# Graph attention layer: one 1024-column copy of a step's transposed exponentials in place of two of 512

**Trace summary.** How to read it: one execution, slowest core, us unless ns; L and a number is a source line. 1 busy time by engine, 2 the same in 40 slices (tenths; PEclk the granted TensorE clock), 3 DMA queues, 4 the chain that set the end, 5 groups by cost and what they waited for, 6 DMA issues and landing times. The chain is left out here.

```text
span 1564.2 us, 28123 instructions
## 1 busy us (share of the span) xinstructions
PE 1433.5 (92%) x9396; PEld 1096.3 (70%) x9396; DVE 1059.2 (68%) x2145; ACT 928.9 (59%) x1682; POOL 268.6 (17%) x406
## 2 busy tenths in 40 slices
PE   5999999979999999999499644999999999999997
PEld 4888888868888888888387432666666666666664
DVE  5988899833242333421677863888988898888896
ACT  3666666642141231411334865988888898888896
POOL 2244344310010000100540021011111111111112
PEclk9999999989999999999799765999999999999999
DMA  7000000000000000000000003322222323131310
GB/s 218 1 1 1 0 0 0 0 25 1 1 0 0 0 0 0 0 0 0 13 1 0 0 0 74 82 68 62 63 65 63 71 53 82 43 89 35 88 39 15
DMA packets 39940, 48.98 MB, mean 31 GB/s; under 512 B 8480, under 2 KB 26272, under 8 KB 39840
## 3 DMA queue, kind: packets, MB, share of 16 engines
q1 hardware_dynamic: 39456, 46.89, 12.3%
q10 hardware_dynamic: 384, 0.79, 0.2%
HBM read 9.90 MB, written 4.19 MB: 9 GB/s over the span
## 5 line engine op out<-in xcount | busy, mean ns | idle before, releaser
L1576 DVE CUSTOM_DVE_ANT_0 l_e_s<-l_pS,keep_neg_a 128x1024 f32<-128x1024 f32 x256 | 312.2, 1220 | 29.9 <-PE l_pS L1455 22.9
L1524 ACT ACTIVATE l_e_s<-l_e_s,l_rmin 128x1024 f32<-128x1024 f32 x256 | 296.2, 1157 | 18.6 <-DVE l_rmin L1576 17.9
L1438 PEld LDWEIGHTS l_pE<-keep_ident,l_e_s 128*128 128x128 f32 x2048 | 220.6, 141 | 108.4 <-issue 103.2
L1438 PE MATMUL l_pE<-keep_ident,l_e_s 128*128 128x128 f32 x2048 | 280.1, 280 | 7.1 <-issue 5.3
L679 PE MATMUL l_ps<-graph_a2t,l_n_hi 128*128 128x512 f32 x512 | 201.3, 393 | 4.4 <-DVE l_n_lo L802 4.4
L679 PE MATMUL l_ps<-graph_a2t,l_n_lo 128*128 128x512 f32 x512 | 200.5, 392 | 0.0
L1455 PE MATMUL l_pS<-l_k,l_q 128*128 128x512 f32 x512 | 192.7, 458 | 7.8 <-DMA l_q<-l_lo_s 7.8
L1532 ACT COPY l_et<-l_pE 128x512 f32<-128x512 f32 x256 | 149.8, 585 | 36.1 <-PE l_pE L1438 33.2
L1469 PE MATMUL l_pV<-l_et,l_v_n 128*32 128x256 f32 x2048 | 155.7, 389 | 0.0
L1585 DVE COPY l_et<-l_pE 128x512 f32<-128x512 f32 x192 | 132.3, 689 | 25.2 <-PE l_pE L1438 23.9
L140 POOL TENSOR_TENSOR l_ln_ve<-l_ln_mv,l_ln_consts 128x2 f32<-128x2 f32 x64 | 12.9, 202 | 691.1 <-DVE l_ln_mv L127 691.1
(11 more groups left out here) (225 smaller groups left out, 2582.6 us busy)
## 6 DMA issues: line engine op xcount, KB each, us to landing
l_q<-l_hi_s SPq DMA_DIRECT2D x128, 64.0 KB, 2.0
l_q<-l_lo_s SPq DMA_DIRECT2D x124, 64.0 KB, 2.0
l_k<-l_hi_s SPq DMA_DIRECT2D x56, 128.0 KB, 2.4
l_k<-l_lo_s SPq DMA_DIRECT2D x56, 128.0 KB, 2.5
keep_x_all<-in_x SPq DMA_DIRECT2D x8, 512.0 KB, 7.1
l_a_f<-in_adj SPq DMA_DIRECT2D x8, 512.0 KB, 10.1
out_x<-l_y SPq DMA_DIRECT2D x32, 128.0 KB, 1.8
l_k<-l_k SPq DMA_DIRECT2D x12, 128.0 KB, 2.8
```

Of the source, the lines that this page charges most:

```text
L1438: last = nc.tensor.transpose(pE[k][:, j * P:(j + 1) * P], e_s[:, st % 4, (4 * k + j) * P:(4 * k + j + 1) * P], keep.ident[:])
L1524: nc.scalar.activation(e_s[:, st % 4, :], e_s[:, st % 4, :], ACT.Exp, bias=rmin[:, st:st + 1], scale=-1.0, accum_out=rsum[:, st // 8, st % ...
L1576: nc.vector.tensor_tensor_reduce(out=e_s[:, st % 4, :], in0=pS[st % 2][:].rearrange("p a b -> p (a b)"), in1=keep.neg_a[:, 2 * ib + i2, :] ...
```

**Starting point.**

| what | value |
|---|---|
| three executions | 1572.59, 1573.17, 1579.14 us; median 1573.17 us |
| span of the profiled execution, first to last instruction | 1564.2 us |
| last layer's transposes, first to last | 975.5 to 1551.5 us |
| TensorE busy in these 576.0 us | 566.57 us |
| VectorE busy in them | 499.17 us |
| ScalarE busy in them | 499.45 us |
| granted TensorE clock in them | 1.00 of full speed |
| ScalarE exponential of one step (1024 columns), mean | 1157 ns |

**Task.**

```python
qkv = h @ W                                  # split into q, k, v of 4 heads
mask = jnp.where(adj == 0, -jnp.inf, 0.0)
scores = jnp.einsum('bhid,bhjd->bhij', q, k) / np.sqrt(HEAD_DIM) + mask
attn = jax.nn.softmax(scores, axis=-1)
out = jnp.einsum('bhij,bhjd->bhid', attn, v)
# x = layernorm(x + out)
```

**Modification.** The two tensors pE[0] and pE[1] become one tensor of two banks, with one pair of semaphores (et_ps, et_done) in place of two. TensorE waits once, for the copy of the whole step before, then does all eight transposes and signals once. One engine then copies all 1024 columns of the step: VectorE in steps 1, 4 and 7 of eight, ScalarE in the five others. Before, ScalarE copied the first bank of every step and, in one step of four, the second as well; VectorE copied the second in three of four.

```diff
@@ -1279,7 +1279,7 @@
     PREP = {10: (X, 0), 11: (X, 1), 12: (K, 0), 13: (K, 1), 20: (Q, 0), 21: (Q, 1), 22: (V, 0), 23: (V, 1)}
     ORDER = list(PREP.values())
     NP = len(ORDER)
-    BOTH = range(1, STEPS, 4)
+    BY_VECTOR = (1, 4, 7)
     ATTEND = {0: [0], 1: [1], 2: [2, 3], 3: [4], 4: [5], 5: [6], 6: [7]}
     LOADS = 16 * 4 * NH
     with ExitStack() as ctx:
@@ -1298,17 +1298,17 @@
         y = m.sb("y", [P, 2, 2, C])
         norm = RowNorm(m, 2)
         pS = [m.ps(f"pS{k}", [P, HALVES, BANK]) for k in range(2)]
-        pE = [m.ps(f"pE{k}", [P, BANK]) for k in range(2)]
+        pE = m.ps("pE", [P, 2, BANK])
         pV = m.ps("pV", [P, PW])
         p_prep = m.ps("p_prep", [P, BANK])
 
-        START = [p_prep[:], pS[0][:, 0, :], pS[0][:, 1, :], pS[1][:, 0, :], pS[1][:, 1, :], pE[0][:], pE[1][:], p_prep[:]]
+        START = [p_prep[:], pS[0][:, 0, :], pS[0][:, 1, :], pS[1][:, 0, :], pS[1][:, 1, :], pE[:, 0, :], pE[:, 1, :], p_prep[:]]
         s = {n: m.sem(n) for n in (
             "passed", "sp_passed", "x_cur", "x_ps", "x_left", "hi_done", "first0", "first1", "first2", "first3", "k_in", "q_in0", "q_in1",
-            "s_ps", "l_done", "e_done", "et_ps0", "et_ps1", "et_done0", "et_done1", "v_ps", "oT_done", "o_ps",
+            "s_ps", "l_done", "e_done", "et_ps", "et_done", "v_ps", "oT_done", "o_ps",
             "rinv0", "rinv1", "scaled", "turned_left", "y_done", "out_done0", "out_done1")}
 
-        CREDIT = {"l_done": 2, "et_ps1": 4, "et_done0": 1, "et_done1": 1, "v_ps": 2, "x_cur": 1, "oT_done": 1, "o_ps": 2, "x_left": 1,
+        CREDIT = {"l_done": 2, "et_ps": 4, "et_done": 1, "v_ps": 2, "x_cur": 1, "oT_done": 1, "o_ps": 2, "x_left": 1,
                   "out_done0": 16, "out_done1": 16}
         block = ctx.enter_context(nc.Block())
 
@@ -1432,12 +1432,10 @@
 
             def turn(b, par, st):
                 pe.wait_ge(s["e_done"], b * STEPS + st + 1)
-                for k in range(2):
-                    free(pe, f"et_done{k}", b * STEPS + st)
-                    for j in range(4):
-                        last = nc.tensor.transpose(pE[k][:, j * P:(j + 1) * P], e_s[:, st % 4, (4 * k + j) * P:(4 * k + j + 1) * P],
-                                                   keep.ident[:])
-                    last.then_inc(s[f"et_ps{k}"], 1)
+                free(pe, "et_done", b * STEPS + st)
+                for j in range(NT):
+                    last = nc.tensor.transpose(pE[:, j // 4, (j % 4) * P:(j % 4 + 1) * P], e_s[:, st % 4, j * P:(j + 1) * P], keep.ident[:])
+                last.then_inc(s["et_ps"], 1)
 
             def scores(b, par, st):
                 ib, h, i2 = st // 8, st % 8 // 2, st % 2
@@ -1459,8 +1457,7 @@
             def attend(b, par, ib, tiles):
 
                 if 0 in tiles:
-                    done(pe, "et_done0", b * STEPS + 8 * ib + 8)
-                    done(pe, "et_done1", b * STEPS + 8 * ib + 8)
+                    done(pe, "et_done", b * STEPS + 8 * ib + 8)
                     if ib == 0:
                         done(pe, "x_left", b * NP + ORDER.index((V, 1)) + 1)
                     free(pe, "oT_done", b * PAIRS + ib)
@@ -1528,13 +1525,10 @@
                 ib, h, i2 = st // 8, st % 8 // 2, st % 2
                 if st % 8 == 0:
                     free(act, "v_ps", b * PAIRS + ib)
-                done(act, "et_ps0", b * STEPS + st + 1)
-                nc.scalar.copy(et[ib % 2][:, h, 0:4, i2 * P:(i2 + 1) * P], pE[0][:].rearrange("p (j i) -> p j i", i=P))\
-                    .then_inc(s["et_done0"], 1)
-                if st in BOTH:
-                    done(act, "et_ps1", b * STEPS + st + 1)
-                    nc.scalar.copy(et[ib % 2][:, h, 4:8, i2 * P:(i2 + 1) * P], pE[1][:].rearrange("p (j i) -> p j i", i=P))\
-                        .then_inc(s["et_done1"], 1)
+                if st % 8 not in BY_VECTOR:
+                    done(act, "et_ps", b * STEPS + st + 1)
+                    nc.scalar.copy(et[ib % 2][:, h, :, i2 * P:(i2 + 1) * P], pE[:].rearrange("p a (j i) -> p (a j) i", i=P))\
+                        .then_inc(s["et_done"], 1)
 
             def copy_sum(b, par, ib):
                 done(act, "v_ps", b * PAIRS + ib + 1)
@@ -1571,7 +1565,7 @@
             def row_min(b, par, st):
                 ib, i2 = st // 8, st % 2
                 done(dve, "s_ps", b * STEPS + st + 1)
-                free(dve, "et_ps1", b * STEPS + st)
+                free(dve, "et_ps", b * STEPS + st)
                 dve.sem_inc(s["passed"], 1)
                 nc.vector.tensor_tensor_reduce(out=e_s[:, st % 4, :], in0=pS[st % 2][:].rearrange("p a b -> p (a b)"),
                                                in1=keep.neg_a[:, 2 * ib + i2, :], scale=1.0, scalar=3e38, op0=ALU.add, op1=ALU.min,
@@ -1579,11 +1573,11 @@
 
             def evacuate(b, par, st):
                 ib, h, i2 = st // 8, st % 8 // 2, st % 2
-                if st % 8 == 0:
+                if st % 8 == BY_VECTOR[0]:
                     free(dve, "v_ps", b * PAIRS + ib)
-                done(dve, "et_ps1", b * STEPS + st + 1)
-                nc.vector.tensor_copy(et[ib % 2][:, h, 4:8, i2 * P:(i2 + 1) * P], pE[1][:].rearrange("p (j i) -> p j i", i=P))\
-                    .then_inc(s["et_done1"], 1)
+                done(dve, "et_ps", b * STEPS + st + 1)
+                nc.vector.tensor_copy(et[ib % 2][:, h, :, i2 * P:(i2 + 1) * P], pE[:].rearrange("p a (j i) -> p (a j) i", i=P))\
+                    .then_inc(s["et_done"], 1)
 
             def finish(b, par, v):
                 n, slot = b * PAIRS + v, v % 2
@@ -1613,7 +1607,7 @@
             def step(at, st):
                 if ahead := at(st + 2):
                     row_min(*ahead)
-                if st not in BOTH and (now := at(st)):
+                if st % 8 in BY_VECTOR and (now := at(st)):
                     evacuate(*now)
                 if (behind := at(st - 10)) and behind[2] % 8 == 7:
                     finish(behind[0], behind[1], behind[2] // 8)
```

**Predicted.** TensorE, busy 566.6 of 576 us in the last layer, sets the pace, and the joint copy lies on its path. Step growth of 8.1 us per graph, 65 us over eight, gives 1573 + 65 = 1638 us, range 1612 to 1660 us.

**After the run.** The kernel now needs 3.6% more time.

The changed kernel takes 1631.01 us (median of four, 1629.92 to 1631.84) against 1574.26 us for the kernel before: a ratio of 1.0364, 95% interval 1.034 to 1.0388. It is slower by about 57 us. The spans of the two profiled executions differ by a little more, 63.9 us, because the one of before was short: its span is 1564.2 us, while seven later executions of the same kernel have spans of 1567.7 to 1572.8 us.

A forecast was written before the change was run, and what follows sets the result against it.

The forecast's parts named there:

- ordinary step: Last layer: steps follow each other after 2.06 us; forecast to grow by 0.22 us behind ScalarE copies, 0.44 us behind VectorE.
- the last step of eight: Last layer: it has no attention product, takes 1.43 us, and grows by about 1.07 us as VectorE copies there.
- The floors: Shortest step in the last layer, transposes plus copy plus handover: about 2.28 us behind ScalarE copies, 2.50 us behind VectorE.
- The sum: Growth of the last layer's steps added up: 8.1 us per graph, 65 us for eight graphs, giving 1638 us.
- its one occurrence with preparation: The last of eight steps where the next graph is prepared: about 0.5 us of growth per graph was put down.
- Step 3 of eight: Last layer, behind a ScalarE copy: forecast to grow 3 x 0.22 us per graph, 0.66 us.
- step 2: Third of each eight steps in the last layer, counted from 0: forecast growth 0 us per graph.
- Steps 5 and 6: Last layer, behind ScalarE copies: forecast to grow 5 x 0.22 us per graph together, 1.10 us.
- The way to the other side: TensorE's queue absorbs the wait and saved instruction costs show, about 5 us: 1568 us; faster by over 0.5% got 0.02.
- The saving: A fixed instruction cost removed on VectorE and ScalarE, neither of which sets the pace; about 5 us if it showed.

**Why the prediction was right in size and direction, and which terms missed.**

**Main cause.** Transposes, copy and transposes of the next step became one loop. The change made the copy of a step's 1024 columns start only when all eight transposes are done, and the next transposes start only when that whole copy has ended (the joint handover of both banks). In the trace of the changed kernel the copy starts 1.10 us after the transposes have begun, and the next transposes start 0.14 us after it ends: a step that VectorE copies lasts 1.10 + 1.23 + 0.14 = 2.47 us and one that ScalarE copies 1.10 + 1.01 + 0.14 = 2.25 us, where TensorE's own work takes 2.06 us in an ordinary step and 1.42 us in the last step of eight. With the banks handed over one by one, the same engines in the same steps copied the same columns in 1579.6 us, against 1631.0 us with the joint handover and 1571.7 us for the kernel before: 8 us go with giving both banks to one engine, 51 us with the joint handover around that engine's copy. The width of the copies is not what cost it: with two copies of 512 columns in place of one and the joint handover kept, the kernel took 1636.2 us in one execution, and that kernel differs from the one of 1579.6 us only in the handover and in holding the two banks as one tensor. The idle time ahead of the transposes fits: it went from 7.1 to 64.3 us.

**Neither half does it alone.** With the joint handover but two 512-column copies on two engines at the same time the kernel took 1593.15 us, 21 us above the kernel before: 1.11 + 0.69 + 0.14 = 1.94 us fits under 2.06 us. The growth was in the last step of eight (1.42 to 1.94 us) and in the step before it, in which VectorE's copy waits its turn behind VectorE's other work, 1.6 us per graph in each; that kernel also gave VectorE one copy more in eight steps, so 21 us is an upper bound for the joint handover. With one engine for both banks but separate handovers it was 8 us. Together they make the copy long and exposed.

**The floors.** The prediction said that no step can be shorter than 2.28 us behind a ScalarE copy and 2.50 us behind a VectorE copy; such steps last 2.26 and 2.48 us. The copy lengths came from neighbours in the profile, 512 and 256 columns on ScalarE and another 1024-column read on VectorE: about 1.0 and 1.22 us forecast, 1.01 and 1.23 us measured. 512 more columns cost ScalarE 1.010 - 0.587 = 0.423 us, 0.83 ns each. The Trainium skill, "ScalarE: Activation LUTs", section "Step-by-step: what each stage is for", gives 0.833 ns per element whatever the function; this trace agrees.

**The sum.** 8.1 us per graph was forecast, 7.46 us was measured; 1638 us against 1631 us. The last step of eight carried 3.71 us of it in the forecast and 3.38 us in the trace; its one occurrence with preparation grew by 0.21 us, not by the 0.5 us that was put down without a working. Two other terms missed, in opposite directions. That they partly cancel, so that the sum came out closer than its terms, is luck:

- Step 3 of eight grew by 0.98 us per graph, not 0.66 us. The prediction took each step as the longer of TensorE's own work and the loop with the copy starting 1.1 us into it, and left out what stands ahead of the copy in its engine's queue. VectorE finishes a pair's output behind its copy in step 1; that delays the next row minimum, and so the exponential that stands ahead of ScalarE's copy. The timeline of the changed kernel:

```profile
1221.29 0.19 DVE L1585 RECIPROCAL l_rinv<-l_rsum 128x8 f32<-128x8 f32 x1
...
1222.65 0.42 DVE L1600 TENSOR_TENSOR l_y<-l_y,keep_x_all 128x256 f32<-128x256 f32 x1 [0.17 <-DVE l_y L1594]
...
1222.99 1.22 DVE L1570 CUSTOM_DVE_ANT_0 l_e_s<-l_pS,keep_neg_a 128x1024 f32<-128x1024 f32 x1
...
1223.98 1.09 PE L1437 MATMUL l_pE<-keep_ident,l_e_s 128*128 128x128 f32 x8
...
1224.25 1.15 ACT L1521 ACTIVATE l_e_s<-l_e_s,l_rmin 128x1024 f32<-128x1024 f32 x1 [0.62 <-DVE l_rmin L1570]
...
1225.40 0.99 ACT L1530 COPY l_et<-l_pE 128x1024 f32<-128x1024 f32 x1
```

 ScalarE sat idle 0.62 us for the row minimum, and its copy started 1.42 us after the transposes had begun at 1223.98, not 1.10 us. With the same VectorE copies but bank-by-bank handover step 3 grew by 0.31 us per graph, and step 2 by 0.26 us. So a part of step 3's growth, and probably the 0.23 us by which step 2 grew here where none was forecast, come with the new split of the copies between the engines and not with the joint handover. The same omission spoiled a forecast made for another placement: with VectorE's copies moved to steps 0, 2 and 5 of eight 1623 us was expected, and 1633.1 us measured. The finishing work then stood ahead of a VectorE copy, which started up to 1.5 us after its transposes.

- Steps 5 and 6 grew by 0.36 us per graph together, not 1.1 us. One of the four steps 5, in which q of the next graph is prepared, lasted 3.58 us before and 2.92 us after. ScalarE's waits show one in the kernel before that is gone in the changed kernel:

```profile
ACT l_hi_s L1520 <- DMA l_k<-l_lo_s: 10.3, 6, 2.3
```

 (us in total, times, longest.) It waited for k's transfers to land before it reused their source. In the changed kernel no such wait is left in ScalarE's list for the last layer; that the slower pace swallowed it, and that this is what shortened step 5 is read from the two traces; no run isolated it.

**The way to the other side.** The prediction gave 0.02 to a faster kernel: TensorE's queue would absorb the wait, as its weight loads run ahead, and some 5 us of saved instruction costs on the copying engines would show. It did not. In the changed kernel the weight loads of a step's transposes start at most 0.04 us ahead of the first transpose, in all steps but one, so nothing of them was hidden under the wait. Here the copy had ended at 1228.86:

```profile
1228.97 0.86 PEld L1437 LDWEIGHTS l_pE<-keep_ident,l_e_s 128*128 128x128 f32 x8 [0.82 <-ACT l_e_s L1521]
1229.01 1.06 PE L1437 MATMUL l_pE<-keep_ident,l_e_s 128*128 128x128 f32 x8 [0.37 <-DVE l_et L1579]
```

**The saving.** The saved fixed cost of an instruction is real and lies off the path. It is smaller than two durations added suggest: split again into two of 512, with the joint handover kept, the copies took 1.08 us on ScalarE and 1.29 us on VectorE, not 1.17 and 1.38 us, and the kernel took 1636.2 us in one execution, against 1631.0 us. The Trainium skill, "ScalarE: Activation LUTs", section "What ACT_TABLE_LOAD costs", says that back-to-back activations overlap by about 93 ns; for the two copies here it is 2 x 0.587 - 1.08 = 0.09 us, so the trace agrees.

**What to carry to other kernels.**

A copy out of PSUM between two writes of the same bank is a loop: write, copy, handover, write. Here that loop, at 2.25 to 2.48 us, came to be longer than the 2.06 us, and in one step of eight 1.42 us, that the writing engine needed. Merging two copies into one saves a fixed cost on engines with slack, but makes the loop longer by the half that used to overlap; compare write + copy + handover with the writing engine's other work in each step, and look first at the step with the least of it. Then walk each copying engine's queue once: what stands ahead of the copy there sets its start.

**What the runs showed of the hardware.**

With the joint handover kept and each 1024-column copy split into two of 512, two copies issued one behind the other without a wait between them overlap by about 0.1 us on both engines: 2 x 0.587 us in 1.08 us on ScalarE, 2 x 0.686 us in 1.29 us on VectorE. A copy of 1024 columns over two PSUM banks lasted 1.01 us on ScalarE and 1.23 us on VectorE. TensorE's transposes started 0.14 us after the end of a 1024-column copy, but in the six middle graphs 0.05 to 0.06 us after the end of the second of two 512-column copies, on ScalarE and on VectorE, and in the last graph 0.14 us again; the cause is open.
